# A graph-attention step whose instruction order is rewritten on every engine

### What is the reference?

```python
def gat(x, adj, W, b, w_src, w_dst, H_w, H_b):        # layers 0, 2, 3
    h = jnp.einsum('bnd,ade->bane', x, W)             # 12 heads of 32
    th = jnp.tanh(h)
    attn = th @ w_src + swap(th @ w_dst)              # a score for each pair of nodes
    attn = jnp.where(attn >= 0, attn, 0.2 * attn)
    attn = softmax(jnp.where(~adj, -999.0, attn), -1)
    out = elu(merge_heads(attn @ h + b))
    gate = sigmoid(x @ H_w.T + H_b)
    return gate * out + (1.0 - gate) * x

x = layernorm(x + gat(x, adj, ...))                   # layer 0
x = layernorm(x + masked_self_attention(x, adj, ...)) # layer 1
x = layernorm(x + gat(x, adj, ...))                   # layers 2 and 3
```

### What does the change do?

In the graph-attention step the order of the calls is rewritten on all four engines; the instructions and their operands stay. `sum_neighbours` is split into `start_half` and `sum_head`, `gat_divide` into `invert_sums` and `gat_divide`, and `scale_values` into `scale_values` and `gate_values`, so that their parts can stand apart; the steps around the attention layer call both parts in the old order. On PE the distance of a score broadcast from its head varies, and other work of graphs n and g+2 follows heads 5 and 11. The diff, cut to its core:

```diff
 # PE
+def start_half(g, half):
+    if half == 0:
+        pe.wait_ge(gvals_ready.sem, gvals_ready.at(g))
+        pe.wait_ge(vals_ready.sem, vals_ready.at(g))
+        pe.wait_ge(neg_adj_ready.sem, neg_adj_ready.at(g))
+    pe.wait_ge(half_read.sem, half_read.at(g, half))
...
+def sum_head(g, h):
     wait_weights(pe, g, h)
...
 def gat_step(g):
-    for i in range(HEADS):
-        if i + 2 < HEADS:
-            broadcast_scores(g, i + 2)
-        elif exists(n):
-            broadcast_scores(n, i + 2 - HEADS)
-        sum_neighbours(g, i)
-        if exists(n):
-            if i == 0:
-                transpose_th(n)
-            elif i == 1:
-                bias_values(n)
-            elif i == 2:
-                scores(n)
-            elif i == 3:
-                gate_part(n, 0, 0)
-                gate_part(n, 0, 1)
-            elif i == 4:
-                relative_scores(n)
-                gate_part(n, 0, 2)
-            elif i == 5:
-                gate_part(n, 1, 0)
-                gate_part(n, 1, 1)
-            elif i == 6:
-                gate_part(n, 1, 2)
-                if exists(ahead):
-                    pe.wait_ge(gd_ready.sem, gd_ready.at(n))
-                    transpose_x(ahead)
-            elif i >= 8 and exists(ahead) and is_gat(ahead):
-                for part in ((0,), (1, 2), (3, 4), (5,))[i - 8]:
-                    values_part(ahead, part // KC, part % KC)
+    prepare, project_ahead = exists(n), exists(ahead) and is_gat(ahead)
+    broadcast_scores(g, 2)
+    start_half(g, 0)
+    broadcast_scores(g, 3)
+    sum_head(g, 0)
...
+    broadcast_scores(g, 7)
+    if prepare:
+        relative_scores(n)
+    sum_head(g, 4)
+    if prepare:
+        gate_part(n, 1, 0)
+    sum_head(g, 5)
+    broadcast_scores(g, 8)
+    if prepare:
+        gate_part(n, 1, 1)
+    if exists(ahead):
+        pe.wait_ge(gd_ready.sem, gd_ready.at(n))
+        transpose_x(ahead)
+    if prepare:
+        gate_part(n, 1, 2)
+    broadcast_scores(g, 9)
+    start_half(g, 1)
+    broadcast_scores(g, 10)
+    sum_head(g, 6)
+    sum_head(g, 7)
+    if project_ahead:
+        values_part(ahead, 0, 0)
+    sum_head(g, 8)
+    if project_ahead:
+        values_part(ahead, 0, 1)
+    sum_head(g, 9)
+    broadcast_scores(g, 11)
+    if project_ahead:
+        values_part(ahead, 0, 2)
+    if prepare:
+        broadcast_scores(n, 0)
+    sum_head(g, 10)
+    if project_ahead:
+        values_part(ahead, 1, 0)
+    sum_head(g, 11)
+    if project_ahead:
+        values_part(ahead, 1, 1)
+    if prepare:
+        broadcast_scores(n, 1)
+    if project_ahead:
+        values_part(ahead, 1, 2)
 # ACT, order of a step (conditions left out)
-load_mask(n) keep_thT(n) keep_h(n) exp_z(b) gate_scale(g) keep_sd_hi(n) normalise_apply(older) exp_gd(n)
-negate_adj(n) keep_vals_hi(n) split_hi(ahead) gate_tanh(n) keep_gvals_hi(n) add_one(g) tanh_h(ahead)
+keep_thT(n) keep_h(n) exp_z(b) keep_sd_hi(n) gate_scale(g) load_mask(n) exp_gd(n) split_hi(ahead)
+gate_tanh(n) negate_adj(n) keep_vals_hi(n) keep_gvals_hi(n) normalise_apply(older) tanh_h(ahead) add_one(g)
 # DVE, order of a step (conditions left out; w1 is weights(g, 1))
-w1 weigh_half(b, 1) w2 gat_divide(b) w3 normalise_rows(older) w4 max_targets(n) place_max(n) split_sd(n) w5
-elu(b) w6 w7 weigh_half(g, 0) w8 split_lo(ahead) w9 keep_vals_lo(n) w10 w11 weights(n, 0)
+weigh_half(b, 1) w1 w2 w3 invert_sums(b) w4 gat_divide(b) normalise_rows(older) w5 max_targets(n) split_sd(n)
+place_max(n) w6 elu(b) w7 weigh_half(g, 0) w8 split_lo(ahead) w9 w10 keep_vals_lo(n) w11 weights(n, 0)
 # POOL, order of a step (conditions left out)
-normalise(older) scale_values(n) [with the gate product] elu_difference(b) keep_gvals_lo(n) gat_back(b)
+normalise(older) scale_values(n) elu_difference(b) gate_values(n) keep_gvals_lo(n) gat_back(b)
```

More of the change, by code:

```diff
@@ L758, in broadcast_scores @@
                     last.then_inc(bcast_ready.sem, 1)
-                def sum_neighbours(g, i):
-                    h = SUM_ORDER[i]
-                    if i == 0:
+                def start_half(g, half):
+                    if half == 0:
+                        pe.wait_ge(gvals_ready.sem, gvals_ready.at(g))
                         pe.wait_ge(vals_ready.sem, vals_ready.at(g))
-                        pe.wait_ge(gvals_ready.sem, gvals_ready.at(g))
                         pe.wait_ge(neg_adj_ready.sem, neg_adj_ready.at(g))
[L767 to L775, removed]
+                    pe.wait_ge(half_read.sem, half_read.at(g, half))
+                    heads = slice(half * HALF, (half + 1) * HALF)
+                    for t in range(NT):
+                        for m in range(NT):
+                            for r in range(2):
+                                nc.tensor.matmul(sums[:, t, :, 1, :], neg_adj[:, g.p, m, t * P:(t + 1) * P],
+                                                 vals[g.p][:, r, m, heads, EV:2 * EV],
+                                                 start=(m == 0 and r == 0), stop=False, skip_group_check=True)
+                def sum_head(g, h):
                     wait_weights(pe, g, h)
@@ new lines, in gat_step @@
+                    prepare, project_ahead = exists(n), exists(ahead) and is_gat(ahead)
[4 more added lines that the diff above has]
+                    if prepare:
+                        transpose_th(n)
+                    broadcast_scores(g, 4)
+                    sum_head(g, 1)
+                    broadcast_scores(g, 5)
+                    if prepare:
+                        bias_values(n)
@@ new lines, in gat_step @@
+                    sum_head(g, 2)
+                    if prepare:
+                        scores(n)
+                        gate_part(n, 0, 0)
+                    broadcast_scores(g, 6)
+                    if prepare:
+                        gate_part(n, 0, 1)
+                    sum_head(g, 3)
+                    if prepare:
+                        gate_part(n, 0, 2)
+                    broadcast_scores(g, 7)
+                    if prepare:
+                        relative_scores(n)
@@ L958, in gat_to_att @@
                             broadcast_scores(g, i + 2)
-                        sum_neighbours(g, i)
+                        if i % HALF == 0:
+                            start_half(g, i // HALF)
+                        sum_head(g, i)
                     score(n, 0)
@@ L1114, in gat_step @@
                     if exists(n):
-                        load_mask(n)
                         keep_thT(n)
                         keep_h(n)
-                    if OFFLOADED:
-                        differences(g, OFFLOADED[0])
                     if is_gat(b):
                         exp_z(b)
[L1122 to L1125, removed]
                     if exists(n):
                         keep_sd_hi(n)
+                    gate_scale(g)
+                    if exists(n):
+                        load_mask(n)
+                        exp_gd(n)
+                    if exists(ahead):
+                        split_hi(ahead)
+                    if exists(n):
+                        gate_tanh(n)
+                        negate_adj(n)
+                        keep_vals_hi(n)
+                        keep_gvals_hi(n)
                     if exists(b) and is_att(b):
@@ L1131, in gat_step @@
                         normalise_apply(older)
[L1132 to L1144, removed]
+                    if prepares_next(g):
+                        for which in (WV, WF) if g.layer + 1 == ATT else (W, H):
+                            split_weights_hi(act, g.layer + 1, which)
                     if exists(ahead) and is_gat(ahead):
                         tanh_h(ahead)
+                    if exists(n):
+                        add_one(g)
                 def keep_q(g):
@@ L1340, in weigh_half, with invert_sums @@
                                             ALU.subtract).then_inc(half_read.sem, 1)
-                def gat_divide(g):
+                def invert_sums(g):
                     r = rden[:, :, :].rearrange("p t (h o) -> p t h o", o=1)
@@ L1345, in gat_divide @@
                     nc.vector.reciprocal(r, weighed[:, :, :, E:EV]).then_inc(rden_ready.sem, 1)
+                def gat_divide(g):
+                    r = rden[:, :, :].rearrange("p t (h o) -> p t h o", o=1)
                     dve.wait_ge(rden_ready.sem, rden_ready.at(g))
@@ L1364, in gat_step @@
                     older = b.prev()
-                    weights(g, 1)
                     if is_gat(b):
                         weigh_half(b, 1)
+                    weights(g, 1)
                     weights(g, 2)
+                    weights(g, 3)
+                    if is_gat(b):
+                        invert_sums(b)
+                    weights(g, 4)
                     if is_gat(b):
                         gat_divide(b)
-                    weights(g, 3)
                     if exists(b) and is_att(b):
@@ L1375, in gat_step @@
                         normalise_rows(older)
```

(21 more changed lines are left out.)

### Where does the old version spend its time?

How to read it: one execution, slowest core, us unless ns; L and a number is a source line. 1 busy time by engine, 2 the same in 40 slices (tenths; PEclk the granted TensorE clock), 3 DMA queues, 4 the chain that set the end, 5 groups by cost and what they waited for, 6 DMA issues and landing times. The chain is left out here.

```text
span 2910.7 us, 72166 instructions
## 1 busy us (share of the span) xinstructions
PE 2485.6 (85%) x26720; PEld 1876.5 (64%) x26816; DVE 2054.1 (71%) x3693; ACT 1415.0 (49%) x2571; POOL 1458.6 (50%) x1329
## 2 busy tenths in 40 slices
PE   6788888886999999999997788888888888888885
PEld 4566666665677777777775566666666666666664
DVE  4777777777566666666665777777777777777776
ACT  3445454544444455455454445454545454545543
POOL 2565656565322233323232565656666666666565
PEclk9999999999999999999999999999999999999998
DMA  1221121211111111111111212121212121212121
GB/s 54 80 63 60 61 65 57 66 55 62 53 43 45 51 50 51 51 51 51 40 48 52 69 59 64 57 68 53 68 56 66 60 64 58 63 58 63 58 63 46
DMA packets 149888, 167.74 MB, mean 58 GB/s; under 512 B 45222, under 2 KB 149808, under 8 KB 149808
## 3 DMA queue, kind: packets, MB, share of 16 engines
q1 hardware_dynamic: 114992, 158.25, 17.1%
q10 hardware_dynamic: 34816, 8.40, 1.3%
HBM read 115.09 MB, written 50.33 MB: 57 GB/s over the span
## 5 line engine op out<-in xcount | busy, mean ns | idle before, releaser
L1322 DVE SCALAR_TENSOR_TENSOR buf_a<-ps_b,mask 128x512 f16<-128x512 f32 x1152 | 772.2, 686 | 131.8 <-PE ps_b L756 118.0
L780 PE MATMUL ps_o<-buf_b,buf_a 128*128 128x66 f16 x9216 | 467.3, 193 | 0.3 <-DVE buf_a L1322 0.3
L260 PE MATMUL ps_h<-w_hi,x_hi 128*128 128x384 f16 x1152 | 378.6, 329 | 100.5 <-DVE x_lo L1295 98.6
L756 PE MATMUL ps_b<-s_parts,pick 128*128 128x256 f16 x2304 | 443.1, 274 | 20.5 <-DVE buf_a L1322 20.2
L780 PEld LDWEIGHTS ps_o<-buf_b,buf_a 128*128 128x128 f16 x9216 | 432.8, 98 | 22.9 <-DVE buf_a L1322 0.4
L262 PE MATMUL ps_h<-w_hi,x_lo 128*128 128x384 f16 x1152 | 378.1, 328 | 0.0
L261 PE MATMUL ps_h<-w_lo,x_hi 128*128 128x384 f16 x1152 | 377.9, 328 | 0.0
L1618 POOL TENSOR_TENSOR buf_b<-buf_g,buf_b 128x792 f16<-128x792 f32 x96 | 231.8, 2414 | 219.8 <-ACT buf_b L1072 219.8
L773 PE MATMUL ps_o<-buf_b,neg_adj 128*128 128x198 f16 x1536 | 172.5, 255 | 192.7 <-DVE buf_e L1339 192.7
L1295 DVE TENSOR_TENSOR x_lo<-ps_t,x_hi 128x768 f16<-128x768 f32 x128 | 122.5, 957 | 294.2 <-ACT x_hi L1028 294.2
L756 PEld LDWEIGHTS ps_b<-s_parts,pick 128*128 128x128 f16 x2304 | 202.7, 98 | 166.8 <-DVE buf_a L1322 70.9
(11 more groups left out here) (125 smaller groups left out, 6176.3 us busy)
## 6 DMA issues: line engine op xcount, KB each, us to landing
x_kept<-x_out SPq DMA_DIRECT2D x96, 384.0 KB, 2.5
x_in<-x_kept SPq DMA_DIRECT2D x96, 384.0 KB, 3.4
x_res<-x_kept SPq DMA_DIRECT2D x96, 384.0 KB, 3.2
x_in<-in_x SPq DMA_DIRECT2D x32, 384.0 KB, 3.4
x_res<-in_x SPq DMA_DIRECT2D x32, 384.0 KB, 3.1
out_x<-x_out SPq DMA_DIRECT2D x32, 384.0 KB, 2.5
mask<-in_adjT ACTq DMA_DIRECT2D x96, 64.0 KB, 1.9
pick<-s_parts SPq DMA_DIRECT2D x192, 6.0 KB
```

The source lines that it names most:

```text
L260: nc.tensor.matmul(dst, x_part, w_hi[:, w, k, :], start=(k == 0), stop=False)
L756: last = nc.tensor.matmul(ps_b[:, h % 2, m * N:(m + 1) * N], pick[:, g.p, h, m * P:(m + 1) * P], s_parts[:, g.p, :], start=True, stop=True)
L780: last = nc.tensor.matmul(sums[:, t, h % HALF].rearrange("p r e -> p (r e)"), w_att[:, h % NW, m, t * P:(t + 1) * P], vals[g.p][:, r, m, h ...
L1322: nc.vector.scalar_tensor_tensor(w_att[:, h % NW], ps_b[:, h % 2, :].rearrange("p (m n) -> p m n", m=NT), 0.0, mask[:, g.p], op0=ALU.is_lt ...
```

### How fast was the old version?

| | before |
|---|---|
| median of 3 runs (lowest to highest) | 2910.5 us (2910.12 to 2910.84) |
| the profiled execution: its time, its span | 2912.5 us, 2910.7 us |
| PE busy, share of span | 2485.6 us, 85% |
| DVE busy | 2054.1 us, 71% |
| POOL busy | 1458.6 us, 50% |
| ACT busy | 1415.0 us, 49% |
| mean granted PE clock | 0.985 |

### What was expected?

TensorE was taken to bound the kernel (busy 166.7 of 200 us). Nearly all of 2.06 us plus 0.7 less 0.4 us gave net 2.35 us a step, over 95 steps 223 us: 2,688 us, range 2,625 to 2,775.

### Faster or slower?

The kernel now needs 13.2% less time.

The changed kernel takes 2527.7 us (median of 4 runs, 2526.84 to 2528.05) beside 2910.67 us of the kernel before on the same chip: a ratio of 0.868 with a 95% interval of 0.867 to 0.870. The granted clock of the profiled execution was 0.985 before and after.

A forecast was written before the change was run, and what follows sets the result against it.

The forecast's parts named there:

- the two great waits: TensorE's waits before the first matmuls of a half (two a step) and before the projection (one), 1.0 us each.
- nearly all of the 2.06 us a step before the halves comes back: TensorE before a half's first matmuls: queued work and VectorE's earlier passes recover nearly all of 2.06 us a step.
- 0.7 of 1.0 us comes back at the projection of the graph after next: TensorE before that projection: earlier transpose and split of x, more heads ahead, recover about 0.7 of 1.0 us a step.
- small waits of a tightly coupled VectorE cost little more: Attention step: small waits of a now tightly coupled VectorE add little cost; no size given.
- with POOL's gate product behind the ELU difference the slack of the gate values is gone, TensorE waits 0.4 us: POOL's gate values: remainder ends about 1.8 us later, step 2.5 us shorter; TensorE waits about 0.4 us at the half.
- The way to the other side: POOL's chain lasts 3.5 us more than reckoned; steps 21.8 us, kernel about 3,015 us; chance of slower 0.06.
- priced TensorE's waits by their idle time and took 17.25 us as its busy part of a step: TensorE's step of 20.7 us: busy part 17.25 us, idle 3.4 us, of which the two named waits make 3.05.

### Why was the prediction too small?

The forecast was 2,688 us, 223 us faster, with 2,625 to 2,775 as the range. The changed kernel took 2527.7 us. The bound was named rightly, the direction and the two great waits too; the steps that put sizes on the sum failed, above all the one that priced TensorE's waits by their idle time alone.

**The main cause.** TensorE no longer waits. In the graph-attention layers it stood still before the change, most of all because VectorE reads the sums of six heads (a half) out of PSUM in two passes, and TensorE may not begin the next half before. Now TensorE has 1.4 us of projections and broadcasts behind head 11, and 2.2 us of gate work, transposes and broadcasts behind head 5, and VectorE begins the read-out as soon as the head ends. TensorE's waits at the places that changed fell from 341 to 31 us, and its busy time by 75 us with them: together the 385 us by which the span fell. That this is the cause was shown from both sides: with TensorE's other work put ahead of the last head of each half and all else as changed, the kernel took 2738.85 us; with VectorE's read-out put back behind one threshold pass it took 2655.28 us. Each time the wait at the halves came back in the profile (180.6 and 135.0 us for 19.1), and no other wait of TensorE grew by more than 0.6 us.

**The step "nearly all of the 2.06 us a step before the halves comes back" held.** 192.7 us of waits became 19.1, 1.83 us on each of 95 steps; between 1800 and 2200 us there is none. Of the 19.1 us, 16.6 stand in the two steps in which VectorE also prepares the next layer's weights.

**The step "0.7 of 1.0 us comes back at the projection of the graph after next" was too careful.** 98.6 us became 5.6, nearly all of it. Between the transposes of x and the projection TensorE had two heads and two broadcasts before; now the last gate part and the start of a half lie there too, and ScalarE splits x before the passes that wait for POOL. The number of heads in between, which the forecast expected to grow, stayed at two.

**The step "small waits of a tightly coupled VectorE cost little more" had the wrong sign.** Two small waits that I left out of the sum fell: the relative scores' from 29.2 us to nothing, the broadcasts' from 20.2 to 3.2 us. Of the 20.2, 13.5 us stood in the two steps with the next layer's weights and only moved, to the 16.6 us at the halves. VectorE at 96% of the step still kept TensorE fed.

**The step "with POOL's gate product behind the ELU difference the slack of the gate values is gone, TensorE waits 0.4 us" failed.** Nothing waited: POOL's remainder of the gate values ends 1.0 us ahead of the half that needs it. I moved its end back by the 1.81 us of the ELU difference, but POOL had made that pass ahead of the remainder before as well, just behind the gate product, and I forgot what else stood there: 2.25 us in which POOL waited for ScalarE's rounding, and ScalarE in turn 2.34 us for TensorE's transposes. From the start of POOL's scaling to the end of the remainder it took 10.0 us before (2104.71 to 2114.74). Now the same passes take 7.8 us (1988.88 to 1996.65): POOL's wait is 0.98 us, and the remainder lasts 1.63 us and not 2.44. The size had no working behind it either: 2.94 us of slack less 1.8 and less the 2.5 of a shorter step make 1.4 us of wait, not 0.4. The way to the other side that I had named, a chain 3.5 us longer through contention with a denser VectorE, did not come: the remainder became shorter. With POOL's old order put back alone the kernel took 2528.53 us, so this whole term was zero.

**The step that priced TensorE's waits by their idle time and took 17.25 us as its busy part of a step failed, and is the largest single miss.** The busy part was busy time (166.7 us of 200) times the step of 20.7 us; with every wait gone it would have left the kernel at about 2,587 us, an estimate from the 3.4 idle us a step over 95 steps. The steps now last 16.53 us at 100% busy. A wait makes busy time itself longer, because the last matmul before it is recorded to its own end. The two matmuls of a score broadcast last 0.38 us, but the next instruction begins 0.22 us after it; the eight matmuls of a head last 0.40 us, and the next begins after 0.24. So where TensorE must wait, 0.16 us more are lost than the idle time shows. Four such waits a step (two halves, projection, relative scores) make 0.64 us, and 17.25 less 0.64 is 16.6. TensorE's busy time fell by 75 us, 0.79 us a step, for the same instructions. The other misses, worked out from the waits over the whole kernel, are smaller: about 46 us at the relative scores and broadcasts, 38 at the gate values, 27 at the projection, and 22 the other way at the halves. The runs say the same: with TensorE's other work put ahead of the last heads, the span was 210.0 us longer than that of the run with only POOL's order put back, in which TensorE has the waits of the changed kernel and as many recorded matmuls (26,816); of it 161.8 us were waits at the halves (180.6 against 18.8), and 47.5 us were busy time (2474.2 against 2426.7). 0.16 us at each of the 184 waits more is 30 of these. A part of the rest are waits too short to leave a gap: the four matmuls of two broadcasts in a row last 0.73 us there, where 0.60 would do by their rate. The remainder stays open. The Trainium skill, on the page "Perfetto Trace Analysis", section "Identifying the Most-Contended Engine", says that matmul busy time is a poor measure of how near TensorE is to its limit, because matmuls are pipelined. This trace agrees that it is a poor measure, and here it stood too high: 83% busy left not 17% but 20% to gain (16.53 of 20.67 us).

**What the forecast did not see: the parts do not add.** TensorE's new order alone gave 96 us, the other engines' orders alone 27.5 us (each in one run), both together 383 us. Alone, each removed the waits it could and met another: TensorE's order met a VectorE that stood 1.7 us for ScalarE and passed 1.0 us of it on to a broadcast; the others' orders met relative scores that came 1.0 us too early for VectorE. Over the whole kernel, TensorE's order freed 176 us of waits and met 90 us of new ones at the broadcasts; the others' orders freed 94.5 us and met 66 at the relative scores.

**A rival that the runs did not bear out.** Where VectorE's two-operand pass stands against POOL's passes is not what pays. With VectorE's remainder of the values put back by one threshold pass the kernel took 2587.59 us, 60 us more, but POOL's passes lasted the same 1.52 and 1.64 us; the loss came from the next threshold pass being late for TensorE, 47.6 us in 96 waits. With POOL's old order put back its remainder lasted 2.15 us for 1.64, beside VectorE's pass again, and nothing was lost. The share of each other moved call on ScalarE and VectorE was not run and stays open.

### What carries over to other kernels?

Where one engine must wait for another's read-out, price both sides from the end of the last producer: the work that the waiting engine still has queued, and everything that stands in the reader's queue ahead of the read-out. Both must be put right, and here they met to within 0.1 us. Take TensorE's floor from the spacing of matmuls in a stretch without gaps and not from its busy time: here every wait hid 0.16 us of its price in the busy figure. And when a chain is shifted, look first for the waits inside it, and for what its engines already did in them; here a wait of 2.25 us took up the shift and shrank to 0.98.

### What did the runs show of the hardware?

A pass of VectorE with two operands from SBUF and a pass of POOL hold each other up here, and the one that starts first keeps its time. Timeline rows, one of VectorE before and then two of the kernel after:

```profile
2112.27 0.98 DVE L1328 TENSOR_TENSOR buf_b<-h_sb,buf_b 128x792 f16<-128x792 f32 x1
```

```profile
1992.53 1.51 POOL L1654 TENSOR_TENSOR buf_g<-h_sb,G 128x792 f32<-128x792 f32 x1
1993.60 1.29 DVE L1359 TENSOR_TENSOR buf_b<-h_sb,buf_b 128x792 f16<-128x792 f32 x1
```

Before, VectorE's remainder (0.98 us) began 0.03 us ahead of POOL's, and POOL's lasted 2.44 us. After, POOL's gate product (1.51 us) runs first, VectorE's remainder begins 0.44 us before its end and lasts 1.29 us in that step, and POOL's remainder, which no longer overlaps it, lasts 1.63 us. The pass that began second is longer by most of the overlap: 0.81 us for 0.95 of overlap before, 0.31 for 0.44 after. The Trainium skill, on the page "Trainium Architecture — The Big Picture", section "What this means for kernel authors", calls the port that the two share an exclusive lock and not a split of bandwidth; the durations here agree but for 0.13 to 0.14 us in each case. It is not on the path here: with POOL's old order put back the remainder of the gate values overlapped VectorE's again and lasted 2.15 us, and the time stayed within 1 us.

I had not expected VectorE to run at 96% (191.56 us of 200) and POOL at 71% beside it without a recorded wait on TensorE in 400 us (1800 to 2200): with the order fixed and durations that repeat, the step came out as regular as the sum of TensorE's matmuls.
